# The walks' masks: stored once per tile instead of eight times, and built and stored in pieces over five steps of layer 0's pass

## The edit

`make_masks` is split in three (`begin_masks`, `scan_masks` for one block of tiles, `end_masks`), called in VectorE's steps 1, 2 and 3. `store_masks` is split as well: the ends and the blocks of the masks are stored in ScalarE's steps 4 and 5. The DRAM tensor holds each tile's mask once, and the walks read each row eight times over with a source stride of zero.

```diff
--- before.py
+++ after.py
@@ -486,9 +486,9 @@
                             nsrc[:, 5 * k:5 * (k + 1)].unsqueeze(2).broadcast_to([P, 5, D]), ALU.mult).then_inc(sent_d, 1)
 
 
-def make_masks(nc, g, dve, c):
-
-    key, least, edge, edgei, ends, mask = g.key, g.least, g.edge, g.edgei, g.ends, g.mask
+def begin_masks(nc, g, dve, c):
+
+    key, least, edge, edgei, mask = g.key, g.least, g.edge, g.edgei, g.mask
     nc.vector.memset(least[:, :], 100.0 * FAR)
     nc.vector.memset(key[T - (TB - 1) * P:, TB - 1, :], -1.0)
     c.step(nc.vector.tensor_scalar(edgei[:, :], g.tile_i[:, 0:1], S - 1, None, ALU.bitwise_and))
@@ -498,27 +498,40 @@
     c.step(nc.vector.tensor_tensor(mask[:, :, 0, :], key[:, :, 1:P + 1], key[:, :, 0:P], ALU.not_equal))
     c.step(nc.vector.tensor_tensor(mask[:, :, 1, :], key[:, :, 1:P + 1], key[:, :, 2:P + 2], ALU.not_equal))
     c.step(nc.vector.tensor_scalar(mask[:, :, 0:2, :], mask[:, :, 0:2, :], FAR, None, ALU.mult))
-    for b in range(TB):
-        nc.vector.tensor_tensor_scan(mask[:, b, 2, :], mask[:, b, 0, :], least[:, :], 0.0, ALU.add, ALU.max)
-        c.step(nc.vector.tensor_tensor_scan(mask[:, b, 3, ::-1], mask[:, b, 1, ::-1], least[:, :], 0.0,
-                                            ALU.add, ALU.max))
+
+
+def scan_masks(nc, g, c, b):
+
+    mask, least = g.mask, g.least
+    nc.vector.tensor_tensor_scan(mask[:, b, 2, :], mask[:, b, 0, :], least[:, :], 0.0, ALU.add, ALU.max)
+    c.step(nc.vector.tensor_tensor_scan(mask[:, b, 3, ::-1], mask[:, b, 1, ::-1], least[:, :], 0.0,
+                                        ALU.add, ALU.max))
+
+
+def end_masks(nc, g):
+
+    edge, ends, mask = g.edge, g.ends, g.mask
     nc.vector.tensor_copy(ends[:, 0, :].unsqueeze(2), mask[:, :, 2, P - 1:P])
     nc.vector.tensor_copy(ends[:, 1, :].unsqueeze(2), mask[:, :, 3, 0:1])
     nc.vector.tensor_tensor(mask[:, :, 0, 0:1], mask[:, :, 0, 0:1],
                             edge[:, :].unsqueeze(1).broadcast_to([P, TB, 1]), ALU.min).then_inc(g.masked, 1)
 
 
-def store_masks(g, act):
+def store_ends(g, act):
 
     act.wait_ge(g.masked, 1)
     for k in range(2):
         act.dma_start(view(g.ends_d.tensor, k * TA, [[1, P], [P, TB]]), g.ends[:, k, :],
                       allow_slow_non_contiguous=True).then_inc(g.masks_out, 16)
-    for b in range(TB):
+
+
+def store_masks(g, act, first, last):
+
+    act.wait_ge(g.masked, 1)
+    for b in range(first, last):
         n = min(P, T - b * P)
-        act.dma_start(view(g.mask_d.tensor, b * P * HS * 4 * P, [[HS * 4 * P, n], [4 * P, HS], [1, 4 * P]]),
-                      g.mask[0:n, b, :, :].rearrange("p k e -> p (k e)").unsqueeze(1)
-                      .broadcast_to([n, HS, 4 * P])).then_inc(g.masks_out, 16)
+        act.dma_start(g.mask_d[b * P:b * P + n, :], g.mask[0:n, b, :, :].rearrange("p k e -> p (k e)")) \
+            .then_inc(g.masks_out, 16)
 
 
 def sort_edges(nc, g, sem, src, dst, etype, attr):
@@ -1078,18 +1091,26 @@
                 def steps(i, tiles=True, more=True):
                     if tiles:
                         widen(4 * i + 1, 1)
+                    if isinstance(i, int) and i == 4:
+                        store_ends(g, act)
                     if here(i - 5):
                         norm(i - 5)
                     if tiles:
                         widen(4 * i + 2, 0)
                     if here(i - 4):
                         move_sums(i - 4)
+                    if isinstance(i, int) and i == 4:
+                        store_masks(g, act, 0, 2)
+                    if isinstance(i, int) and i == 5:
+                        store_masks(g, act, 4, TB)
                     if tiles:
                         widen(4 * i + 3, 1)
                     if here(i - 5):
                         move(i - 5)
                     if here(i - 4):
                         stats(i - 4)
+                    if isinstance(i, int) and i == 4:
+                        store_masks(g, act, 2, 4)
                     if tiles and more:
                         widen(4 * i + 4, 0)
                     if here(i - 3):
@@ -1097,7 +1118,6 @@
 
                 for m in range(4):
                     widen(m, m % 2)
-                store_masks(g, act)
                 widen(4, 0)
                 act.wait_ge(ready, 1)
                 for i in range(1, WARM):
@@ -1262,6 +1282,14 @@
                             group(R * i + (q - 1) * G, ws[q * G:q * G + G])
                         if tiles and (more or q < 3):
                             choose(4 * i + q + 1, (q + 1) % 2)
+                        if isinstance(i, int) and i == 1 and q == 3:
+                            begin_masks(nc, g, dve, c)
+                        if isinstance(i, int) and i == 2:
+                            scan_masks(nc, g, c, q)
+                        if isinstance(i, int) and i == 3 and q < 3:
+                            scan_masks(nc, g, c, 4 + q)
+                        if isinstance(i, int) and i == 3 and q == 3:
+                            end_masks(nc, g)
                         if q == 0 and here(i - 5):
                             scales(i - 5)
                         if q == 0 and here(i - 4):
@@ -1281,7 +1309,6 @@
                 choose(2, 0)
                 group(G)
                 choose(3, 1)
-                make_masks(nc, g, dve, c)
                 nc.vector.memset(eps[:, :], EPS)
                 group(2 * G)
                 choose(4, 0)
@@ -1570,7 +1597,8 @@
                         sp.wait_ge(fell, s - 1)
                         if first:
                             sp.wait_ge(firsts, s - 1)
-                    sp.dma_start(mask[:, b, :, :].rearrange("p k e -> p (k e)"), g.mask_d[s * P:(s + 1) * P, :]) \
+                    sp.dma_start(mask[:, b, :, :].rearrange("p k e -> p (k e)"),
+                                 view(g.mask_d.tensor, s * S * 4 * P, [[4 * P, S], [0, HS], [1, 4 * P]])) \
                         .then_inc(mask_in[b], 16)
                     sp.dma_start(ends[:, b, :, :], view(g.ends_d.tensor, s * S, [[0, HS], [TA, 2], [1, S]])) \
                         .then_inc(mask_in[b], 16)
@@ -2804,7 +2832,7 @@
         g.pair_d = nc.dram_tensor("pair_d", (NP, 2 * D), F32, kind="Internal").ap()
         g.stash_d = nc.dram_tensor("stash_d", (P, 2 * NP), F32, kind="Internal").ap()
         g.local_d = nc.dram_tensor("local_d", (T * P,), BF16, kind="Internal").ap()
-        g.mask_d = nc.dram_tensor("mask_d", (T * HS, 4 * P), BF16, kind="Internal").ap()
+        g.mask_d = nc.dram_tensor("mask_d", (T, 4 * P), BF16, kind="Internal").ap()
         g.ends_d = nc.dram_tensor("ends_d", (2, TA), F32, kind="Internal").ap()
         g.identb = sb("identb", [P, P], BF16)
         g.lead, g.rest = sb("lead", [P, NS]), sb("rest", [P, NS])
```

## The computation

```python
# layer 0
h = relu(layernorm(x)); x = x + L0(h, edge_attr, src, dst)     # sums h[src] and edge_attr by dst
# layer 1 (8 heads), layer 3 (2 heads)
w  = einsum('ehd,ehd->eh', q[dst], k[src])
mx = segment_max(w, dst)                                       # running maximum of each segment
ex = exp(w - mx[dst]); den = segment_sum(ex, dst)
agg = segment_sum(ex / den[dst] * v[src], dst)
# layer 2: relational sums by (dst, edge type)
```

## Where the time went without the edit

| | before |
|---|---|
| time, median of 3 runs | 6139.04 us (6136.8 to 6143.99) |
| profiled execution, its time | 6141.08 us |
| profiled execution, its span | 6139.0 us |
| TensorE busy | 4275.8 us (70%) |
| VectorE busy | 4081.3 us (66%) |
| ScalarE busy | 1215.3 us (20%) |
| GpSimd busy | 4084.6 us (67%) |
| granted TensorE clock, mean | 0.726 |
| layer 0's gathers | 832, the first at 199.0 us, the last at 1287.7 us |

### Its profile

One profiled execution on the slowest core, in us unless ns is written; L12 is line 12 of the kernel. 1 busy time (PEld: TensorE's weight loads), 2 busy tenths in 40 slices (PEclk: granted clock), 3 DMA queues, 4 the chain that ended last, 5 costly groups with the idle time before them and its releaser, 6 DMA issues. The chain is left out here.

```text
span 6139.0 us, 90163 instructions
## 1 busy us (share of the span) xinstructions
PE 4275.8 (70%) x19028; PEld 3421.8 (56%) x19028; DVE 4081.3 (66%) x11899; ACT 1215.3 (20%) x3505; POOL 4084.6 (67%) x4195
## 2 busy tenths in 40 slices
PE   4687878757777777787778787544444457777776
PEld 3576767646666666444555555333333346666665
DVE  8455555548888887745666666444444458888886
ACT  5122222221111111351111111011111112222221
POOL 2477777757777774105777777577777767777773
PEclk9777777766776666997888888655555557777776
DMA  2434343434444444265454554322222254444443
GB/s 57 127 111 117 114 117 114 117 93 137 134 137 133 137 133 87 66 258 201 152 159 153 158 158 149 66 66 66 67 67 65 66 110 135 142 145 140 143 146 64
DMA packets 451977, 737.64 MB, mean 120 GB/s; under 512 B 103370, under 2 KB 309283, under 8 KB 444996
## 3 DMA queue, kind: packets, MB, share of 16 engines
q0 software_dynamic: 173296, 436.67, 26.0%
q1 hardware_dynamic: 269684, 289.63, 14.4%
q10 hardware_dynamic: 8592, 6.82, 0.5%
HBM read 613.74 MB, written 120.20 MB: 120 GB/s over the span
## 5 line engine op out<-in xcount | busy, mean ns | idle before, releaser
L1554 POOL DMA_INDIRECT xh<-pair_d,src_i x1658 | 1639.9, 989 | 581.4 <-issue 473.8
L2380 POOL DMA_INDIRECT l2e_rows<-msg_d,msg_i x829 | 799.6, 965 | 444.6 <-issue 227.5
L964 POOL DMA_INDIRECT l0e_rows<-node_d,src_i x832 | 790.6, 950 | 306.9 <-issue 225.5
L819 POOL DMA_INDIRECT l2f_rows<-msg_d,msg_i x829 | 783.2, 945 | 289.4 <-issue 244.7
L1119 PE MATMUL l0e_ps<-l0e_rows,l0e_sel 128*128 128x256 f32 x1664 | 753.2, 549 | 246.1 <-DVE early_acc L1184 184.7
L853 PE MATMUL l2f_ps<-l2f_rows,l2f_sel 128*128 128x128 f32 x1664 | 428.0, 424 | 577.6 <-DVE l2f_sel L872 367.2
L853 PEld LDWEIGHTS l2f_ps<-l2f_rows,l2f_sel 128*128 128x128 f32 x1664 | 373.3, 316 | 659.9 <-DVE l2f_sel L872 406.7
L2493 PE MATMUL l2e_ps<-l2e_rows,l2e_sel 128*128 128x256 f32 x1664 | 539.2, 450 | 185.5 <-DMA l2e_rows<-msg_d,msg_i 138.4
L1184 DVE TENSOR_TENSOR early_acc<-early_acc,l0e_ps 128x264 f32 x832 | 356.5, 428 | 436.0 <-PE l0e_ps L1120 223.2
L884 DVE TENSOR_TENSOR xh<-xh,l2f_ps 128x128 f32 x832 | 238.3, 286 | 513.3 <-PE l2f_ps L853 406.1
L2552 DVE TENSOR_TENSOR l_acc<-l_acc,l2e_ps 128x256 f32 x832 | 348.6, 419 | 302.6 <-PE l2e_ps L2493 299.2
(11 more groups left out here) (435 smaller groups left out, 7790.6 us busy)
## 6 DMA issues: line engine op xcount, KB each, us to landing
l0e_rows<-in_edge_attr_dram SPq DMA_DIRECT2D x832, 64.0 KB, 1.8
msg_d<-l2a_msg SPq DMA_DIRECT2D x50, 1024.0 KB, 3.9
l1te_local<-local_d SPq DMA_DIRECT2D x52, 512.0 KB, 4.5
l2e_local<-local_d SPq DMA_DIRECT2D x52, 512.0 KB, 5.7
l3te_local<-local_d SPq DMA_DIRECT2D x52, 512.0 KB, 5.2
xh<-pair_d,src_i POOLq DMA_INDIRECT x1658, 2.8
msg_d<-l2e_msg SPq DMA_DIRECT2D x50, 512.0 KB, 3.3
l0e_rows<-node_d,src_i POOLq DMA_INDIRECT x832, 2.5
```

Of the source, the lines that this page charges most:

```text
L819: pool.indirect_dma_start(rows[:, t % R, :], None, table, bass.IndirectOffsetOnAxis(index[:, t:t + 1], 0)) \
L964: pool.indirect_dma_start(rows[:, t % R, 0:D], None, table, bass.IndirectOffsetOnAxis(g.src_i[:, t:t + 1], 0)).then_inc(gathered[t % R], 16)
L1554: pool.indirect_dma_start(rows[:, t % R, :], None, g.pair_d, bass.IndirectOffsetOnAxis(g.src_i[:, t:t + 1], 0)).then_inc(gathered[n % RG], 16)
L2380: pool.indirect_dma_start(rows[:, t % R, :], None, table, bass.IndirectOffsetOnAxis(index[:, t:t + 1], 0)).then_inc(gathered[t % R], 16)
```

## Timing with the edit

The kernel needs nearly the same time, 0.32% less.

The changed kernel takes 6120.66 us (median of 11 runs, 6106.15 to 6127.16) against 6139.0 us before (12 runs). The ratio is 0.9968, 95% interval 0.9959 to 0.9978, that is 19.6 us off by the ratio (14 to 25) and 18.3 us by the medians. Two of the 12 runs before (6290.2 and 6295.38 us) were slow ones and are left out of the ratio. The profiled execution has a span of 6120.3 us, its own time is 6122.41 us, its mean granted clock 0.731.

What follows compares the result with a forecast made beforehand. TensorE and VectorE were taken to set the pace of layer 0's edge pass. 26 us of stalls plus 6 of backlog less 3 of added mask work gave 29 us off, so 6110 us, range 6099 to 6121.

Steps and rivals of the forecast that it cites:

- TensorE and VectorE set the pace and never catch up: Layer 0's edge pass: these two engines set its pace, so whatever they lose at the start moves its end.
- 26 us: TensorE's idle time in the VectorE burst and VectorE's wait for its next product, less 1: Start of layer 0's edge pass: stalls of 8.87 + 18.18 us, less about 1 of ordinary wait, 26 us off.
- 6 us more, as the backlog of full slots never forms: Layer 0's pass after the stall: without it some of the backlog never forms, an estimated 6 us off.
- 3 us for the mask work in pieces: VectorE in layer 0's pass: about 4 us at step 1's end, 0.8 us a quarter step afterwards; charged 3 us.
- The walks: I count nothing: Mask reads in the walks: as many bytes as before, by repeated source rows; no time charged.
- The feared 0.5 us for each of 104 mask loads: In the walks: mask loads with repeated rows land later, adding 52 us, net 6162 us; chance of slower 0.02.

## Looking back

### Why the prediction was right, and where it was not

Forecast were 6110 us, range 6099 to 6121, and faster by over 0.2% with a chance of 0.93; measured were 6120.66 us, ratio 0.9968 (0.9959 to 0.9978). The direction and the place were right. The size was not: 29 us were forecast, 18 to 20 came. The median lies 0.34 us inside the range, while single runs of the changed kernel lie 21 us apart, so that it fell inside and not just outside is luck.

**The main cause.** The gain comes from freeing ScalarE's instruction queue. Before the change seven stores in a row held it for 26.56 us at a point where TensorE's next selection matrix stood behind them, and TensorE waited 21.67 us for it:

```profile
257.61 1.22 PE L1119 MATMUL l0e_ps<-l0e_rows,l0e_sel 128*128 128x256 f32 x2 [21.67 <-ACT l0e_sel L1028]
```

Neither the bytes on the DMA engines nor the place is the cause, but the length of one uninterrupted hold. Masks stored once, in the old place and in one go, held ScalarE for 4.17 us; step 3 of layer 0's pass ended 17.6 us earlier than before (315.0 to 297.4 us) and the kernel took 0.9964 of its time. The same kernel with 16.43 us of ScalarE copies added, and no more DMA, ended step 3 at 310.0 us and took 0.9997. TensorE's idle time ahead of the 17th tile was 21.67, 2.83 and 15.66 us in the three. Eight-fold masks, stored in steps 4 and 5 one block at a time, kept the DMA engines at 377 GB/s and still ended the pass 21.8 us earlier than before (23.6 us with the whole change); in one burst they held ScalarE for 21.53 us and gave 16.0 us of that back. Storing once and storing in pieces are thus two cures of one ill; each is enough alone to bring most of the gain, and the change has both. In the Trainium skill, "Perfetto Trace Analysis", section "DMA Instruction — HWDGE (DVE, Sync)", the issuing sequencer is free for its next instruction only when all descriptors of a DMA have been generated. The traces agree in what they can show, the time that an issue takes and that the next instruction waits for it: the eight-fold stores held ScalarE for up to 8.1 us each, the single ones in the changed kernel for 0.33 to 0.90 us, and before the change ScalarE's next widening started at 256.91 us, 0.1 us behind the last store's issue.

**"TensorE and VectorE set the pace and never catch up": right.** Both traces show 46 waits of TensorE for VectorE's additions, 184.7 us in all, and 20.4 to 20.5 us for a step of 16 tiles from the eleventh counted window on. From there to the end of the pass the distance between the two kernels stays at 23.3 to 23.6 us.

**"26 us: TensorE's idle time in the VectorE burst and VectorE's wait for its next product, less 1": nearly right, measured at 24.4 us.** The addition of the 25th tile, ahead of the first piece of mask work, starts at 269.44 us before and 245.04 us after. How much of the burst's share lasts to the end of the pass is open. With the burst left where it was and only the bytes cut, step 3 ended 4.7 us later than in the changed kernel (297.4 against 292.7 us), yet the pass ended 1.7 us earlier (1279.5 against 1281.2 us). The steps between do not settle it: in four kernels with the same code there they took 260.4 to 271.7 us in all.

**"6 us more, as the backlog of full slots never forms": this step failed.** It took TensorE's slow pace after the stall for a consequence of the stall. Without the stall TensorE still took 1.19 to 1.20 us for a pair of its matmuls until about 307 us, 49 matmuls in the 15 us from 260 on in both kernels, and from 261 us on GpSimd again found its slots full every 5.12 us. From the end of step 3 to the end of the pass the lead grew from 22.3 to 23.6 us; these 1.3 us, within the scatter of those steps, are all that could be counted for it.

**"3 us for the mask work in pieces": about 2 us.** The lead of 24.4 us at the 25th tile was 22.3 us at the end of step 3, when the pieces were done.

**"The walks: I count nothing": not settled.** The pass gained 23.6 us, the profiled executions differ by 18.7 us, so 4.9 us are lost behind it. With repeated reads alone, over an otherwise unchanged kernel, the time was 0.9987 of before (0.9978 to 0.9997), so the reads as such do not make it slower by an amount that can be seen; over eight kernels the part behind the pass varies by 7 us. The feared 0.5 us for each of 104 mask loads did not come.

**Sum.** Of the 29 us forecast for the kernel the pass gave 23.6 us; what is missing there is mainly the 6 us of backlog. The kernel gave 18 to 20; the other 4 to 5 us are within what single profiled executions vary.

What stays open: what sets TensorE's pace in the steps between the end of step 3 and about the fourteenth counted window. Adding 16.43 us of copies made the end of step 3 12.6 us later (297.4 and 310.0 us), but the end of the pass 25.6 us later (1279.5 and 1305.1 us). The next two steps took 18.8 and 16.7 us in the one and 20.8 and 21.9 us in the other. In the second of them TensorE was busy for 13.50 us with 82 matmuls in the one, at a granted clock of 1.00, and for 19.98 us with 83 in the other, at 0.69. No run shows whether the hold itself brings that slower pace about.

### What to carry to other kernels

An engine that both computes and issues DMAs is stopped for as long as its issues take, so look in the timeline for the length of one uninterrupted run of issues and compare it with the idle time that the engine has there anyway (here 4.5 us between two widened groups); cut the run to pieces below that, or shrink it. In this kernel either one sufficed. When a later stretch varies from one execution to the next, compare two kernels at a mark ahead of it and by many whole times; the end of the stretch in one execution each (here good to some 10 us) cannot tell a gain of 5 us. Where two changes are made together, one run of each alone tells which of them was needed.

### What the runs showed of the hardware

The granted clock did not always tell TensorE's speed at the start of this pass. From 260 to 275 us the column reads 0.50 (1.2 GHz) before and 1.00 (2.4 GHz) after, and both kernels do 49 matmuls in 15.00 us. In the kernel with repeated reads alone, whose layer 0 is that of before, it reads 1.00 there as well, again with 49 matmuls. From 190 to 215 us it reads 1.00 while the pairs take 1.19 to 1.20 us. In steady steps the two agree, 1.20 us for a pair at 0.50 and 0.68 us at 1.00, as in these two stretches of the changed kernel:

```profile
568.00:573.00 5.00, 5.00 (x18) 4.28 (x18) 2.26 (x7) 1.03 (x2) 3.51 (x4) 0.51 0.36 98
576.00:583.00 7.00, 4.25 (x25) 3.62 (x24) 3.65 (x15) 2.66 (x10) 5.34 (x6) 1.00 0.37 110
```

Why the column differs early in the pass the runs do not show; durations were the better guide.

While the two small stores of the masks' ends were under way, 3.5 KB each in 4-byte elements, the DMA engines were busy out of proportion. The busy time by stretch of the changed kernel, in which they are issued at 298.2 us:

```profile
297.00:302.00 5.00, 5.00 (x17) 4.32 (x16) 3.09 (x11) 0.66 (x1) 3.68 (x4) 1.00 0.71 65
302.00:307.00 5.00, 5.00 (x19) 4.30 (x19) 2.05 (x6) 1.03 (x2) 3.78 (x4) 1.00 0.97 28
```

A share of 0.97 goes with only 28 GB/s, against 1.09 and 377 GB/s in the eight-fold stores one block at a time. The queues tell whose packets take the time. From 300 to 303.5 us, before the first mask store, they read (packets, MB, share of the 16 engines' time), first GpSimd's gathers, then the small stores:

```profile
q0 software_dynamic: 34, 0.08, 88.9%
q10 hardware_dynamic: 743, 0.00, 12.1%
```

So it is mostly the gathers' own packets that last longer: from 285 to 293 us their queue had 192 packets in a share of 17.2%. From these rows a gather's packet took about 1.5 us of an engine against 0.11 us, an estimate. That the small stores slow them is inferred from the stretch alone: they are the only thing in it that the stretch before lacks on the DMA queues. TensorE was busy without a break from 290 to 305 us all the same.
